# Four down weights loaded and split at the end of the scan, two MLP sets ahead of the row projections

### What is the reference?

```python
x = x + mamba_block(layernorm(x))         # x: (4, 1024, 512)
x = x + attention(layernorm(x))

# mamba_block(u), per sequence
h = u + mamba(rmsnorm(u, norm1))          # projection, selective scan over 1024 steps
#   y = (scan(...) + x * D) * silu(z);  mamba = y @ out_w        "row projection"
xn = rmsnorm(h, norm2)
out = h + (silu(xn @ gate_w.T) * (xn @ up_w.T)) @ down_w.T    # D_FF = 1408 = 11 x 128
```

### What was edited?

At the end of `stage12` one DMA brings rows 0 to 511 of `down_w` (four down weights) into a buffer that the scan no longer uses. ScalarE writes their heads at tiles 120 to 123 of the second half, VectorE their tails behind the last scan. `stage3` waits for no weight in downs 0 to 3. Its loads stand in the order: downs 4 to 7, set 8, z, set 9, y, out_w, x. The wait for the last stores of y moves from the end of `stage12` to the places in `stage3` that need it. ScalarE splits downs 4 to 7 and set 8 ahead of silu(z), set 9 behind it. TensorE's order becomes: downs 0 to 7 with gate and up of set 8 ahead of down 7, gate and up of set 9, the four projections, down 8, set 10, the turns. On VectorE the tails of y stand in set 8, and layer norm, the four residual adds and the normalising in one block in set 9.

```diff
+        down_home = -(-nc.sbuf_base // 32) * 32
+        parts = sb("parts", [P, 4, TT])
+        staged = sb("staged", [P, 4, TT])
+        down_head, down_tail = (persist["at"](f"down_{part}", [P, FIRST_DOWNS, DM], down_home + 4 * FIRST_DOWNS * DM * n, F32R)
+                                for n, part in enumerate(("head", "tail")))
+        persist["down_head"], persist["down_tail"], persist["home"]["down"] = down_head, down_tail, down_home
         dtw_head = sb("dt_w_head", [P, DM], F32R)
...
-        X, H = xb, staged
+        X, H, down_raw = xb, staged, xb
...
                 for n in range(4, HIDDEN):
                     load_set(n)
+                sp.dma_start(down_raw[:, :, :],
+                             d["down_w"][0:P * FIRST_DOWNS, :].rearrange("(n p) m -> p n m", p=P)).then_inc(next_loaded, 16)
                 store_y(6)
                 store_y(7)
                 sp.wait_ge(h_stored, 16)
                 sp.wait_ge(persist["own_loaded"], 16)
-                for u in range(2):
-                    sp.wait_ge(y_stored[u], 16 * (ITS // 2))
                 for n in range(4):
                     sp.wait_ge(staged_stored[n], 16 * len(range(n, UP * len(STAGED), 4)))
...
+                    n = i - DOWN_AT
+                    if 0 <= n < FIRST_DOWNS:
+                        act.wait_ge(next_loaded, 80)
+                        act.wait_ge(y_tail_done, NC)
+                        nc.scalar.activation(down_head[:, n, :], down_raw[:, n, :], ACT.Copy).then_inc(out_head_done, 1)
...
+                def first_down_tail(n):
+                    dve.wait_ge(out_head_done, NC + n + 1)
+                    dve.wait_ge(turned, NS * UP + NC)
+                    nc.vector.tensor_tensor(down_tail[:, n, :], down_raw[:, n, :], down_head[:, n, :].bitcast(F32), ALU.subtract)
...
                 scan(UP * HALF_TILES - 1)
+                for n in range(FIRST_DOWNS):
+                    first_down_tail(n)
                 for i in range(HALF_TILES, LAST_TILE):
                     first_half(i)
                 evacuate(ITS - 1)
...
 
-        return n - RING + 1 if n - RING >= HIDDEN else min(HIDDEN, RING * (n - HIDDEN + 1))
+        return n - RING + 1 if n - RING >= HIDDEN else HIDDEN - 1 if n == HIDDEN + 2 else 0
+
+    split_count = lambda n: n - FIRST_DOWNS + 1
...
-                def load_down(g):
-                    first, end = DOWN_GROUPS[g]
-                    dst = raw_rows[:, first:end, :] if first < 6 else gu_squares[:, first - 6:end - 6, :]
-                    src = d["down_w"][P * first:P * end, :].rearrange("(n p) m -> p n m", p=P)
-                    sp.dma_start(dst, src).then_inc(down_loaded[g], 16)
-
-                load_down(0)
-                for buf, name in ((Z, "z_s"), (Y, "y_s")):
-                    if name == "y_s":
-                        load_down(1)
-                    sp.dma_start(buf[:, :, :], d[name][:, :, TT:].rearrange("k p t -> p k t")).then_inc(yz_loaded, 16)
+                    sp.wait_ge(w_ready if kind == "set" else extra_ready, split_count(n) if kind == "set" else n + 1)
+
+                sp.dma_start(H[:, :, :], d["down_w"][P * FIRST_DOWNS:P * HIDDEN, :].rearrange("(n p) m -> p n m", p=P)).then_inc(down_loaded, 16)
+                load_item(0)
+                sp.dma_start(Z[:, :, :], d["z_s"][:, :, TT:].rearrange("k p t -> p k t")).then_inc(yz_loaded, 16)
+                load_item(1)
+                for u in range(2):
+                    sp.wait_ge(y_stored[u], 16 * (UP * NC // 2))
+                sp.dma_start(Y[:, :, :], d["y_s"][:, :, TT:].rearrange("k p t -> p k t")).then_inc(yz_loaded, 16)
                 sp.dma_start(out_raw, d["out_w"].rearrange("(c p) m -> p c m", p=P)).then_inc(out_loaded, 16)
-                load_down(2)
                 sp.dma_start(X[1][:, :, :], rows_v("x")[1]).then_inc(x_loaded[1], 16)
-                for i in range(len(ITEMS)):
-                    if i < 2:
-
-                        sp.wait_ge(w_ready, 3 * (i + 1))
-                    else:
-
-                        wait_split(i - 2)
+                for i in range(2, len(ITEMS)):
+                    wait_split(i - 2)
                     load_item(i)
-                    if i == 1:
+                    if i == 2:
                         sp.wait_ge(out_tail_done, NC)
                         sp.dma_start(X[0][:, :, :], rows_v("x")[0]).then_inc(x_loaded[0], 16)
                         sp.wait_ge(y_tail_done, NC)
...
-                for n in range(4):
+                for n in range(FIRST_DOWNS, HIDDEN):
                     split_single(n)
+                split_set(HIDDEN)
                 for c in range(NC):
                     silu(c)
-                for n in range(4, 6):
-                    split_single(n)
+                split_set(HIDDEN + 1)
                 for c in range(NC):
                     head_out(c)
-                for n in range(6, HIDDEN):
-                    split_single(n)
                 for c in range(NC):
                     head_y(c)
...
                         if n == OUT_F:
-                            split_set(HIDDEN)
-                        elif HIDDEN < n + 2 < SETS:
+                            for s in range(NS):
+                                square(s)
+                            root()
+                            act.wait_ge(s_ready, 1)
+                            nc.scalar.activation(s_sr[:, :, :], w_sr[:, :, :], ACT.Sqrt).then_inc(s_ready, 1)
+                        if HIDDEN + 1 < n + 2 < SETS:
                             split_set(n + 2)
...
-                for n in range(SETS):
-                    pool.wait_ge(w_head_done, n + 1)
+                for n in range(FIRST_DOWNS, SETS):
+                    pool.wait_ge(w_head_done, split_count(n))
...
                     gate_y(c)
                 for c in range(NC):
                     tail_out(c)
-                for c in range(NC):
-                    tail_y(c)
-                layer_norm()
...
                             nc.vector.tensor_tensor(gu, gu, gu_ps[:, 1, :], ALU.mult).then_inc(gu_done, 1)
+                            if m == 0:
+                                for c in range(2):
+                                    tail_y(c)
                             dve.wait_ge(guh_done, m + 1)
                             nc.vector.tensor_tensor(gu_tail[:, gu_place(n), :], gu, gu_head[:, gu_place(n), :].bitcast(F32),
...
                         if t + 1 < UP:
-                            if f == LN_F:
+                            if n == HIDDEN:
+                                for c in range(2, NC):
+                                    tail_y(c)
+                            if f == OUT_F:
+                                layer_norm()
+                                for s in range(NS):
+                                    residual(s)
                                 switches()
-                            if OUT_F <= f < OUT_F + NS:
-                                residual(f - OUT_F)
-                            if f == NORM_F:
                                 normalise()
                             if f == NF - 1:
                                 first_rows()
                 def down(n):
...
                             last.then_inc(ready, 1)
+                        if t + 1 < UP and f == OUT_F:
+                            for s in range(NS):
+                                project(s)
                         if f:
                             down(n - 1)
-                        if t + 1 < UP and OUT_F <= f < OUT_F + NS:
-                            project(f - OUT_F)
                         if t == UP - 1 and f in TURN_F:
```

More of the change, by code:

```diff
@@ L31 @@
 HIDDEN = 8
+FIRST_DOWNS = 4
 HALF_ARENA = 2 * 4 * SEQ + 2 * 4 * OWN
@@ L92, in stage12 @@
     SET_TILES = 2 * NC
+    DOWN_AT = HALF_TILES - 8
     SETS_TILE = {SETS_AT + SET_TILES * n + j: (n, j) for n in range(HIDDEN) for j in range(SET_TILES)}
@@ L143, in stage12 @@
         dtx_sb = x_rep
-        staged = sb("staged", [P, 4, TT])
         work = sb("softplus", [P, 5, TT])
         mag, pos, one_e, log_w, inv_w = (work[:, n, :] for n in range(5))
-        parts = sb("parts", [P, 4, TT])
         both_in = sb("both_in", [P, 2, REP, TT], F32R)
@@ L204, in stage12 @@
         scanned, carried, multiplied, summed = sem("scanned"), sem("carried"), sem("multiplied"), sem("summed")
-        y_out, y_stored = sem("y_out"), [sem("y_stored0"), sem("y_stored1")]
+        y_out, y_stored = sem("y_out"), persist["y_stored"]
         next_loaded, silu_z, gated = sem("next_loaded"), sem("silu_z"), sem("gated")
@@ L1060, in stage3 @@
         ITEMS += [("extra", n - NF - 1)] if 0 <= n - NF - 1 < len(EXTRAS) else []
-    LN_F, OUT_F, NORM_F = 4, 5, 9
+    OUT_F = 9
     NEXT_F, TURN_F = 7, (8, 9)
@@ L1072, in gu_place @@
         return n if n < NF else NF - 2 + (n - NF) % 2
-    DOWN_GROUPS = [(0, 1), (1, 6), (6, HIDDEN)]
-    def group_of(n):
```

(72 more changed lines are left out.)

### What does the profiler show before the change?

The page is one execution under the profiler, slowest core; times in us unless marked ns, Lnnn a source line. Parts: engine busy times, 40 slices in busy tenths (PEclk is TensorE's granted clock), DMA queues, the critical chain, the costliest instruction groups (busy, mean ns, idle before and its releaser), DMA issues. The chain is left out here.

```text
span 991.8 us, 10458 instructions; the slowest of 8 cores (976.5 to 991.8 us)
## 1 busy us (share of the span) xinstructions
PE 824.1 (83%) x3420; PEld 454.4 (46%) x3420; DVE 743.8 (75%) x924; ACT 470.1 (47%) x758; POOL 609.8 (61%) x465
## 2 busy tenths in 40 slices
PE   3388979898988758789888847998888898989898
PEld 2243424344322213333433415776667786655455
DVE  6279999999999989996999955254665462676675
ACT  4455754666465453664766625142234221244352
POOL 3048769998989876896999946132322390164163
PEclk9759858889755557856999977898999998999799
DMA  7522633263162820602411019421434159346001
GB/s 215 117 65 71 153 100 68 88 160 116 39 142 85 217 70 1 159 22 63 97 43 33 1 41 324 123 64 53 149 108 115 43 178 246 78 87 178 2 2 43
DMA packets 69798, 98.10 MB, mean 99 GB/s; under 512 B 7024, under 2 KB 29808, under 8 KB 69744
## 3 DMA queue, kind: packets, MB, share of 16 engines
q1 hardware_dynamic: 69744, 97.44, 36.5%
HBM read 68.51 MB, written 25.17 MB: 94 GB/s over the span
## 5 line engine op out<-in xcount | busy, mean ns | idle before, releaser
L469 POOL TENSOR_TENSOR s_hc<-s_h,s_C_in 128x512 f32<-128x512 f32 x256 | 331.6, 1317 | 100.4 <-DVE s_h L766 89.8
L635 ACT ACTIVATE s_dt_ps<-s_dt_ps,s_negA 128x512 f32<-128x512 f32 x256 | 168.0, 660 | 155.5 <-PE s_dt_ps L933 154.5
L949 PE MATMUL s_dtx_ps<-s_both_in,s_spread 64*128 64x512 f32 x256 | 144.5, 598 | 68.8 <-DVE s_dtxB L749 50.7
L933 PE MATMUL s_dt_ps<-s_both_in,s_spread 64*128 64x512 f32 x256 | 159.8, 624 | 19.7 <-DVE s_h L766 19.6
L749 DVE TENSOR_TENSOR s_dtxB<-s_dtx_ps,s_B_in 128x512 f32<-128x512 f32 x224 | 150.0, 670 | 33.1 <-PE s_dtx_ps L949 32.6
L766 DVE TENSOR_TENSOR_SCAN s_h<-s_dt_ps,s_carry,s_dtxB 128x512 f32<-128x512 f32 x128 | 161.1, 1269 | 7.2 <-issue 7.2
L766 DVE TENSOR_TENSOR_SCAN s_h<-s_dt_ps,s_dtxB 128x512 f32<-128x512 f32 x128 | 154.9, 1210 | 2.4 <-issue 1.6
L1340 POOL TENSOR_TENSOR s_w_tail<-s_raw,s_w_head 128x1536 fp32r<-128x1536 f32 (+1 forms) x20 | 58.8, 2947 | 125.4 <-ACT s_w_head L1229 107.5
L949 PEld LDWEIGHTS s_dtx_ps<-s_both_in,s_spread 64*128 64x128 f32 x256 | 54.9, 231 | 167.0 <-DVE s_dtxB L749 97.8
L957 PE MATMUL s_y_ps<-s_hc,s_gather 128*32 128x512 f32 x512 | 97.1, 841 | 2.9 <-POOL s_hc L469 2.9
L933 PEld LDWEIGHTS s_dt_ps<-s_both_in,s_spread 64*128 64x128 f32 x256 | 58.1, 227 | 77.9 <-DVE s_h L766 69.0
(11 more groups left out here) (328 smaller groups left out, 1575.7 us busy)
## 6 DMA issues: line engine op xcount, KB each, us to landing
s_C_in<-C_s SPq DMA_DIRECT2D x32, 256.0 KB, 7.8
both_s<-s_parts SPq DMA_DIRECT2D x28, 256.0 KB, 2.7
s_both_in<-both_s SPq DMA_DIRECT2D x28, 256.0 KB, 6.2
s_k_stack<-k_s SPq DMA_DIRECT2D x12, 512.0 KB, 8.1
k_s<-s_kq_out SPq DMA_DIRECT2D x8, 512.0 KB, 3.8
s_raw<-down_w SPq DMA_DIRECT2D x15, 256.0 KB, 4.5
s_raw<-gate_w SPq DMA_DIRECT2D x14, 256.0 KB, 3.6
s_raw<-up_w SPq DMA_DIRECT2D x14, 256.0 KB, 4.0
```

The source lines that it names most:

```text
L469: nc.gpsimd.tensor_tensor(hc[:, w % 8], h[:, w % 8], C_in[:, it % 2, v % 4], ALU.mult).then_inc(multiplied, 1)
L635: nc.scalar.activation(decay(w), decay(w), ACT.Exp, scale=negA[:, i:i + 1]).then_inc(exp_done, 1)
L933: nc.tensor.matmul(decay(w), spread[0:64, q], both_in[0:64, u, r, :], start=True, stop=True).then_inc(dt_ready, 1)
L949: nc.tensor.matmul(dtx_ps[:, n % 2], spread[64:P, q], both_in[64:P, u, r, :], start=True, stop=True).then_inc(dtx_ready, 1)
```

### What were the times without the change?

| | |
|---|---|
| time, median of 3 runs (lowest to highest) | 993.64 us (993.64 to 996.16) |
| the profiled execution: its own time, its span on core 4, the slowest | 993.55 us, 991.8 us |
| spans of the 8 cores | 976.5 to 991.8 us |
| granted TensorE clock, mean of each core | 0.822 to 0.844 |
| busy share: TensorE matmul, VectorE, ScalarE, GpSimd | 83%, 75%, 47%, 61% |
| last scan of `stage12` ends (about) | 581 us |
| `stage3` begins (about) | 588 us |

### Faster or slower?

New time over old: 0.9858, so faster.

| | before | after |
|---|---|---|
| time, median of 6 runs, us (lowest to highest) | 994.30 (993.47 to 996.75) | 979.51 (976.16 to 984.59) |
| ratio after / before, 95% interval | | 0.9858, 0.9828 to 0.9887 |
| profiled execution: own time, span of the slowest core, us | 993.55, 991.8 (core 4) | 979.92, 978.2 (core 5) |
| spans of the 8 cores, mean, us | 984.4 | 970.9 |
| median granted clock, cores 0 to 3, cores 4 to 7 | 0.834, 0.834 | 0.835, 0.817 |

The kernel is 14.8 us faster. This is from the changed kernel's timeline of core 5 (start us, us, engine, what, [idle before <-releaser]); it answers to the earlier trace rows.

A forecast was written before the change was run, and what follows sets the result against it. TensorE was taken to bound the kernel where the change acts. Gains of 6.5 (seam), 2.0 and 4.5 (waits) and 2 us (clock) sum to 15, less 1 us for the norm: 979.5 us, range 973 to 987.

The forecast's parts named there:

- The seam: Between the stages, last y to first down: last y about 1.5 us later, first down near 590, 6.5 us gained.
- The waits for weights and for the tails of y: TensorE's waits after the first down and ahead of the first projection: both covered, 2.0 and 4.5 us gained.
- The clock: Downs at clock 0.50 after idle time take twice as long; shorter idle time was counted as 2 us gained.
- The deduction of 1 us for the norm: Norm block in the second stage, with only down 8, set 10 and down 9 to hide it: 1 us lost.
- The rival: Second stage: late y tails and norm block make TensorE wait over 15 us ahead of projections and turns; 997 us, slower 0.03.

The follow-up runs named there:

- preload alone: Kernel before with four down weights loaded and split at the end of the scan and the y-store wait moved, old order kept; 985.0 us, ratio 0.9917.
- order alone: Changed kernel with the four downs loaded and split at the start of the second stage; 978.64 us, ratio 0.9859; measured again 978.16 us, ratio 0.9883.

### Why the prediction came true, and where its terms were off

The forecast was 979.5 us in a range of 973 to 987, and 979.51 us was measured, a gain of 14.8 us where the sum said 14. The mechanism was right; that the time was hit so closely is luck, as the clock below shows. **The main cause is shown: TensorE bounds this stage, and between the last scan and the second half's first set its idle time and the half-speed stretches behind it went away.** From the last scan to that point a core took 91.4 us before and 78.2 us after (mean of 8), a gain of 13.2 us; the mean span fell by 13.5 us (the last scan ended 1.0 us later, the rest behind set 11 took 1.3 us less). What removed the idle time is above all the order. With the new order of loads and engines and the moved wait for the store alone, the four downs still loaded and split in the second stage, the stage took 79.7 and 79.3 us and the kernel 0.986 and 0.988 of the time before, in two measurements; with the four downs split at the end of the scan and the moved wait alone, the stage took 84.3 us and the kernel 0.992. What the regrouping of VectorE's work is worth by itself was not measured.

Point by point:

- **The seam, that is the first down starting earlier because its weight is ready and the stage no longer ends with the store, 6.5 us forecast: 5.4 us.** From the last scan to the first down it went from 13.4 to 8.0 us (means of 8 cores). The down starts 1.8 us behind the last y instead of 9.4. The price was under-sized: the forecast took 1 us for each of the four tails on VectorE, but on the slowest core a tail that ran beside GpSimd's multiplies took up to 1.75 us and one behind them 0.68 (mean of the four 1.26), and y came 2.2 us later, not 1.5. The part of the seam that was the wait for the store is 1.7 us: with that wait put back, down 0 started 3.5 us behind y.
- **The waits for weights and for the tails of y, 2.0 and 4.5 us forecast from core 4: 2.4 and 3.5 us, as means of 8 cores, both gone.** The forecast credited the first to the four ready downs, but the new order alone removed it too. The terms are not independent either. The preload alone made TensorE wait longer for y's tails, 6.4 instead of 3.5 us, since its downs were done sooner; the order alone removed both waits. In the stage preload alone gained 7.1 us and order alone 11.7 to 12.1, together 16.4 in the profile with an undisturbed clock: 2.4 to 2.8 us are counted by both, the moved wait for the store, which both kernels have, among them.
- **The clock, 2 us forecast for shorter stretches at half speed: this is the term that was mis-sized, twice over.** Matmuls at half speed start 0.43 us apart instead of 0.23. From down 0 to set 11 they filled 11.4 us per core before (mean) and 4.7 after, so the shorter idle times gave 3.1 us, not 2 (6.7 us times 0.20 over 0.43). Against that, the changed kernel's first profile ran at a granted clock of 0.81 for 54 to 56 us on cores 4 to 7 and for 15 us on the others. That cost about 3.2 us per core in this stage: profiled again in another measurement, with a clock of 1.00 there, the same kernel took 75.0 us for the stage instead of 78.2 (4.5 us less from down 0 to the turns, 1.3 us more from there to set 11). Its time there was 973.6 us, but the kernel before was faster there as well; the ratios, 0.983 and 0.986, differ by 2.7 us, which lies within their intervals. The forecast knew only the two levels of its rows. Undisturbed, the stage gained 16.4 us, more than the sum's 14; the loss at 0.81 happened to cancel the surplus.
- **The deduction of 1 us for the norm, whose adds, squares and root stand in one block: no loss seen.** From the first turn to set 11 it took 10.9 us before and 10.3 us after with an undisturbed clock. VectorE's x_tail still holds TensorE for 3.2 us at the turns, as before.
- **The rival, loads of z, y and out_w behind two sets making the tails of y late, at 997 us: it did not come about, though the margin was narrow.** On core 5, in the first profile, the last tail of y ended at 623.5 us, and the first projection started at 625.7. The first projection in fact starts later behind the last scan than before (45.7 against 37.0 us), and that is harmless, because sets 8 and 9 stand ahead of it. The danger was real the other way round: with the new order but without the preload, and the sets loaded behind z, y, out_w and x and split later, TensorE waited 3.0 us for set 8 on average and the kernel took 6.1 us more than with the sets loaded ahead of them.

What lowered the clock to 0.81 stays open. The trace of the changed kernel's first profile shows it on all four cores of a die, for 53.6 us on cores 4 and 5, 56.2 on 6 and 7 and 15.1 on 0 to 3. The Trainium skill, TensorE: Matmul & The Clock Gate, in its Part 1 under "Seeing it yourself", tells of a peak-current limiter that takes a whole die to 13/16 of the clock when several of its cores run dense matmuls, and "holds it while the load lasts". The trace agrees in the level, 0.81, and in that all cores of a die were lowered. The duration disagrees on cores 0 to 3, which were back at 1.00 after 15 us with TensorE as busy as before, and the second profile had all 8 cores at 1.00 in this stage with the same work. What decides between the two was not tried; in the first measurement the mean clocks of cores 4 to 7 lay between 0.798 and 0.824 in all six runs, in the second between 0.827 and 0.848.

### What carries over to other kernels?

When an engine that sets the pace waits at a seam between stages, look first for work of its own whose inputs depend on nothing that arrives late, and put it ahead of the work that waits: moving two weight sets ahead of four projections gained more than readying four weights early, because work that is ready sooner ahead of a fixed chain is partly given back as a longer wait ahead of it (here 3.5 us grew to 6.4), while work moved ahead of the wait also keeps TensorE at full clock (11.4 us at half speed became 4.9 to 5.2). The loads and splits have to move with the work (the same order of TensorE's work with the sets loaded and split last kept 5.1 of 11.2 us). Compare stages by distances from a common event, core by core, and with the clock beside them, or a few us of clock will pass for an effect of the change, or hide one.

### What was not expected of the hardware?

- A granted clock of 0.81 in tens of us of unbroken matmuls: matmuls 0.26 us apart instead of 0.23 us, on all four cores of a die, in one profile of the changed kernel and not in the other. Cores 4 to 7 were at 0.81 again several times between 665 and 830 us; from set 11 to the end the kernel took 315.0 us with these stretches and 314.3 us in the profile without them.
- A VectorE tensor_tensor of 128x512 with both inputs in SBUF took 1.74 us beside GpSimd's multiplies and 0.68 us after GpSimd had ended; a multiply of GpSimd took 1.71 us beside it and 1.29 us without. The Trainium skill, SBUF — State Buffer, "SBUF: two separate sides", says that such a VectorE instruction and a GpSimd one that reads SBUF take turns at a shared pair of ports, each holding it for the whole instruction. By that, the trace agrees in kind: one of each took 1.67 us from start to start, nearly the sum of 0.60 and 1.26 us that each needs from start to start alone. Work put on VectorE while GpSimd multiplies cost two and a half times as much here, and GpSimd's a third more.
